# Edge sums: ScalarE releases VectorE for a step's landed rows before, instead of after, its copy of the turned marks of the step two further on

### Which function is being tuned?

```
# layer 0; layer 1 does the same for each of 8 heads, and without self loops
e     = leaky_relu(a_src[src] + a_dst[dst], 0.2)      # one score per edge
emax  = segment_max(e, dst, N)
ex    = exp(e - emax[dst])
denom = segment_sum(ex, dst, N)
agg   = segment_sum(ex / denom[dst] * xp[src], dst, N)
```

### What was edited?

In a round of ScalarE, the wait for the landed rows of step i-2 and the signal to VectorE stand ahead of `keep(i)`, not behind it. The instructions are the same ones. `keep(i)` itself waits for TensorE to have turned step i; the wait for landed rows now stands before it too.

```
--- before.py
+++ after.py
@@ -771,11 +771,11 @@
                     side.scalar(a, i)
                     if valid(i - 3):
                         expose(i - 3)
-                    if valid(i):
-                        keep(i)
                     if valid(i - 2):
                         a.wait_ge(landed, landed_of(i - 2))
                         a.sem_inc(ready, 1)
+                    if valid(i):
+                        keep(i)
 
             @block.vector
             def _(v):
```

### What does the profiler show before the change?

One profiled execution on the slowest core, in us unless ns is written; L12 is line 12 of the kernel. 1 busy time (PEld: TensorE's weight loads), 2 busy tenths in 40 slices (PEclk: granted clock), 3 DMA queues, 4 the chain that ended last, 5 costly groups with the idle time before them and its releaser, 6 DMA issues. The chain is left out here.

```text
span 1867.8 us, 33348 instructions
## 1 busy us (share of the span) xinstructions
PE 1521.4 (81%) x9468; PEld 1263.8 (68%) x9468; DVE 1155.1 (62%) x3311; ACT 657.8 (35%) x2160; POOL 1009.5 (54%) x1093
## 2 busy tenths in 40 slices
PE   4488888898898968999936886988888867899991
PEld 4355656687775657999923775766666646799991
DVE  7586767775686663221174887878888888521214
ACT  4432222234324553333324434543322326423230
POOL 4577775777771002555403777777777722255540
PEclk9698998899999989999967999999999995999995
DMA  7533333333331055666563344444343302677667
GB/s 143 146 106 106 106 103 83 106 107 108 106 107 29 1 187 175 211 214 215 167 158 98 109 110 109 109 110 110 108 110 110 108 16 85 215 209 216 208 191 216
DMA packets 148022, 244.17 MB, mean 131 GB/s; under 512 B 53398, under 2 KB 83397, under 8 KB 147587
## 3 DMA queue, kind: packets, MB, share of 16 engines
q0 software_dynamic: 48384, 134.19, 25.8%
q1 hardware_dynamic: 97335, 106.27, 19.5%
q10 hardware_dynamic: 2124, 1.54, 0.4%
HBM read 210.48 MB, written 31.21 MB: 129 GB/s over the span
## 5 line engine op out<-in xcount | busy, mean ns | idle before, releaser
L683 POOL DMA_INDIRECT es_rows<-table,eall x784 | 746.0, 952 | 336.8 <-issue 235.6
L703 PE MATMUL bank<-es_msg,es_one 128*125 128x264 f32 x976 | 254.9, 406 | 87.0 <-DVE es_msg L826 87.0
L703 PE MATMUL bank<-es_rows,es_won 128*125 x976 | 261.7, 414 | 70.2 <-DVE es_won L823 69.8
L766 ACT ACTIVATE es_oneT<-bank 125x512 bf16<-125x512 f32 x244 | 145.3, 596 | 372.7 <-PE bank L722 370.8
L703 PEld LDWEIGHTS bank<-es_msg,es_one 128*125 128x125 f32 x976 | 177.1, 191 | 123.3 <-DVE es_msg L826 95.8
L703 PEld LDWEIGHTS bank<-es_rows,es_won 128*125 128x125 f32 x976 | 185.0, 200 | 104.0 <-issue 76.7
L1407 DVE TENSOR_TENSOR xT<-bank,xT 128x256 f32<-128x256 f32 x112 | 47.6, 425 | 327.2 <-PE bank L1258 327.2
L1301 ACT ACTIVATE xT<-bank,ffn_b1s 128x128 f32<-128x128 f32 x448 | 128.1, 369 | 303.0 <-PE bank L1248 303.0
L1248 PE MATMUL bank<-ffn_xbT,ffn_w 128*128 128x128 f32 x1792 | 220.1, 276 | 0.0
L1258 PE MATMUL bank<-ffn_w,xT 128*128 x896 | 211.6, 379 | 0.0
L1248 PEld LDWEIGHTS bank<-ffn_xbT,ffn_w 128*128 128x128 f32 x1792 | 210.8, 193 | 0.1
(11 more groups left out here) (448 smaller groups left out, 2347.9 us busy)
## 6 DMA issues: line engine op xcount, KB each, us to landing
ffn_w<-in_L_ffn_W SPq DMA_DIRECT2D x112, 512.0 KB
es_rows<-table,eall POOLq DMA_INDIRECT x784
ffn_w<-yrows SPq DMA_DIRECT2D x16, 560.0 KB
ffn_w<-in_L_ffn_W SPq DMA_DIRECT2D x2, 4096.0 KB
xrows<-acc SPq DMA_DIRECT2D x10, 560.0 KB
table<-acc SPq DMA_DIRECT2D x5, 577.5 KB
table<-acc SPq DMA_DIRECT2D x5, 564.4 KB
xT<-yrows SPq DMA_DIRECT2D x4, 560.0 KB
```

The source lines that it names most:

```text
L683: pool.indirect_dma_start(rows[:, q % R, w, :], None, m.table[H], bass.IndirectOffsetOnAxis(ap=m.eall[:, at:at + 1], axis=0)).then_inc(gat ...
L703: ins = pe.matmul(sum_banks[p % 2][0:P, 0:W], left, right, start=(w == 0), stop=(w == BW - 1))
L766: a.activation(oneT[:, p % 2, :], turn_bank[0:P, :], ACT.Copy).then_inc(kept, 1)
```

### How long did it take before?

| | |
|---|---|
| median of 3 runs | 1868.52 us |
| profiled execution, its own time | 1869.52 us |
| its span | 1867.8 us |
| mean granted TensorE clock | 0.922 |
| PE, DVE, ACT, POOL busy | 81%, 62%, 35%, 54% |
| edge sums of layer 0, first to last `es_z` sum (L846) or exponential | 84.1 to 575.8 us |
| edge sums of layer 1, last exponential and last `add` (L809) | 1527.8 and 1529.19 us |
| gathers (L683) | 784, 952 ns each |

### What did the forecast say?

Edge sums bound by GpSimd's gathers, elsewhere by the steps' cycle through VectorE, ScalarE and TensorE. Layer 0's 9 us plus layer 1's 5 us gave 14 us off 1868.5: 1854.5, predicted as 1855 us, range 1842 to 1865.

### What happened to the run time?

The edit saved 0.83% of the run time.

The changed kernel takes 1850.77 us (median of 4 runs, 1849.94 to 1852.12); the kernel before, beside it, 1866.64 us (4 runs). That is 15.9 us less, a ratio of 0.9917 with a 95% interval of 0.9902 to 0.9932. The prediction was 1855 us, 1842 to 1865.

A forecast was written before the change was run, and what follows sets the result against it.

The forecast's parts named there:

- the count behind it: Layer 0: about six rounds with the mixer's projection gain before GpSimd's slots run out, giving 9 us.
- six rounds of 1.57 us: Layer 0: VectorE's first mixer operation starts at the projection's end, 302.44 instead of 304.01 us, six or so times: 9 us.
- a cap of 14.5 us: Layer 0: the gain cannot exceed GpSimd's waits for free slots, 14.5 us in all.
- only 0.29 us of it: Layer 1, mixer output rounds: VectorE's mixer operation needs ScalarE's two, so at most 0.29 of 1.26 us idle goes.
- The rival: Late gathers put ScalarE's copy and side work before the exponential: 0.1 us in 244 steps, about 1878 us; slower 0.06.
- The prediction's term: Layer 1: 25 tiles at up to 0.29 us give up to 7 us, of which 5 us were taken.

### Why was the prediction right?

**The main cause.** The signal that landed rows can be used stood on ScalarE's queue behind a copy that waits for TensorE to turn other marks, and TensorE had them queued behind pieces of the mixer. VectorE's waits for the signal fell from 145.1 to 69.8 us with the change. Of the 145.1 us, 89 us were waits that ended within 0.35 us after the start of such a copy. What shows that it is the turned marks: with ScalarE left in its old order and only TensorE turning the marks ahead of its mixer work, no wait ended so any more (100.0 us of waits for the signal were left), layer 0's slot waits, GpSimd's waits for free room for gathered rows, went as with the change, and the kernel took 1840.13 us instead of 1868.7 us. And with the signal taken off ScalarE altogether, VectorE waiting for the landed rows itself, it took 1852.39 us, the changed kernel 1850.77 us. The page "PSUM — Partial Sum Buffer" of the Trainium skill (section "Engine vs sequencer instructions") says that ScalarE's and VectorE's queues are strictly first in, first out; for ScalarE the trace agrees: before, the sum over landed rows that waits for the signal started in none of 240 steps ahead of the copy on whose far side the signal stood, and with the change in 145.

**Layer 0: the size was right within 3 us, but the count behind it was not.** The prediction took 9 us, as six rounds of 1.57 us, under a cap of 14.5 us, the wait of GpSimd for free slots. The 1.57 us are right: before, VectorE's first mixer operation started 1.58 us after the projection's end (median of 25 rounds), and with the change 0.04 us. But there are 25 such rounds and not six, all before the last long slot wait was over; no row stood behind the six. By the 25th, VectorE was 28.7 us ahead of the kernel before (208.0 us after the first gather for 236.7 us). (A part of that is the register load told of below.) What set the gain is the cap; that a count of six gave 9 us, close to it, was luck. The stretch from first gather to last add shrank by 11.8 us, and with the change in layer 0 only the kernel took 1856.08 instead of 1866.1 us, 10.0 us less. The cap was the right way to think: from the first to the last gather, layer 0 takes 490 to 493 us in every profiled kernel once slot waits (12.3 us before, none after) are taken off, and whatever VectorE gains beyond those waits is not seen. Halfway, step 62 of 122 (from 0) still came 24.4 us earlier, 275.3 instead of 299.7 us after the first gather, of which the layer kept 11.8 us.

**What the prediction left out: a register load.** It counted the idle of VectorE as a wait for landed rows or for turned marks. A part was neither. Every eighth round, between the copy and the signal, ScalarE loaded eight landing counts into registers, 1.72 us each, and the change draws that load too ahead of the copy, into time in which ScalarE waits anyway. With the load alone drawn ahead and signal and copy in their old order, the kernel took 1860.74 instead of 1867.04 us: 6.3 us. This doesn't add to the rest, since both take away the same slot waits (4.1 us of 12.3 us were left with the load alone, none with the signal alone). It is in layer 0 only; layer 1 stayed at 523.5 us.

**Layer 1: right, and so was the reason for so small a gain.** VectorE's idle per tile was 1.26 us, and the prediction allowed only 0.29 us of it, since VectorE's next mixer operation has to wait until ScalarE's two of the same round end. After the change those operations come every 8.49 us (8.73 us before), 0.25 us less per tile, and the 1.26 us for the signal have become a wait of 1.00 us for ScalarE's mixer operation. 24 times 0.25 us are 6.0 us, of 6.6 us in the stretch; with the change in layer 1 only the kernel took 4.5 us less. The prediction's term was 5 us. What holds the rest is the order on TensorE, not the mixer itself: with the marks turned first it is 8.05 us per tile.

**The rival didn't come.** The prediction's way to a slower kernel was that, with late gathers, copy and side work of ScalarE come between landing and exponential. The wait exists: VectorE's wait for the exponential ahead of the weighing grew from 12.7 to 23.6 us in layer 0 and from 1.6 to 14.1 us in layer 1. It has no price that shows: with the copy not held back at all, layer 1's part of this wait was 1.9 us again and the kernel no faster (1852.39 us). In layer 1, 12.8 of the 14.1 us fall before the first of VectorE's mixer output operations, while gathers are issued back to back. That this slack is why it costs nothing was argued and not tried by itself.

**The sum.** 9 + 5 = 14 us were predicted, 15.9 us measured. The prediction's 1855 us is 4 us high, half of it because it subtracted from a median of 1868.52 us where more runs of the kernel before gave 1866.64 us.

**What stays open.** Layer 0 scatters by some 3 us between profiled launches with one order there (511.8 and 509.0 us with the old one, 500.1 and 497.5 us with the new one). One part is TensorE's granted clock: a projection of 1.96 us took 3.75 us at 0.50, in one round of one launch. So shares smaller than 3 us, as the exact overlap of signal and load, aren't settled. The new order on ScalarE and the marks turned first on TensorE weren't tried together.

### What carries over to other kernels?

A signal that only passes on a wait should stand on its queue ahead of work that waits for something else; look also for what is hidden between the two, such as a register load, which the busy shares of the page leave out. Price it with two limits: what the next condition of the released work is (here 0.25 of 1.26 us were left), and what bounds the stage at all (here the gathers, so that only the slot waits could be won). Where the thing waited for is itself queued behind other work, moving it ahead on its own engine can give more than moving the signal: 28.6 us against 15.9 us here.

### What did the runs show of the hardware?

Eight register values cost ScalarE 0.548 us from the table of steps and 1.724 us from that of landing counts, VectorE 0.596 and 1.834 us (the latter in the run in which it waits itself). Both tables lie in SBUF. The first holds 32-bit integers and the second 16-bit ones; that this is the cause wasn't tried. The page "Runtime: NRT & Kernel Launch" of the Trainium skill (section "Instruction fetch mechanics") gives about 200 ns a register for such loads in bulk, 1.6 us for eight as an estimate: the table of counts agrees with 1.72 us, the table of steps doesn't, with 0.55 us.

The signal that stood on ScalarE's queue behind the copy went out at the start of the copy, not at its end: in the round of layer 0 looked at, the copy started at 302.71 us and took 0.60 us, and the sum that waited for the signal started at 302.89 us, 0.18 us after the start. A register load between the two put it off to 1.94 us.
